# An attention layer and a feed-forward network in one kernel: loads, looks and the flag of the last sequence moved

## The chip, the cores and the metric

The kernel runs on one core of a Trainium2 chip. The metric is the device time of one execution in microseconds. The kernel before was timed three times: 1807.17 us median, 1805.06 lowest, 1808.04 highest. One more execution was profiled; all durations below are from that one.

## The reference, cut to what matters

Eight sequences of 512 rows with 256 columns pass through an attention layer and a gated feed-forward network, each followed by a layer norm:

```
h   = layernorm(x) * ln_scale + ln_bias
c_q, c_kv = h @ w_down_q.T, h @ w_down_kv.T               # 128 columns each
q, k, v   = up-projections of c, 16 heads of 64;  q and k rotated
attn = softmax(q @ k.T / 8);  out = (attn @ v) @ w_out.T + x
x1  = layernorm(x + out)
f   = silu(x1 @ w1.T * s1) * (x1 @ w2.T * s2)             # 1024 columns
f   = gelu(f @ h1.T * sh1);  f = gelu(f @ h2.T * sh2)
out = layernorm(x1 + f @ w3.T * s3)
```

All of it is float32. The kernel splits operands into a high and a low part in a shorter format, and multiplies with both.

## The kernel before, in words

Every engine has its own program, written out in order; semaphores tie them together. First come all eight sequences of attention (`body(b)`), then all eight of the network (`network_seqs`).

**A head.** In a sequence, heads 0 to 15 follow one another. While head h is worked on, TensorE makes the scores of head h+1 (`scores`, L628) in two pairs of banks; VectorE takes their maxima (`maxes`, L871); ScalarE makes exponentials (`exps`, L739). TensorE transposes the exponentials of head h in four pieces (`transposes`, L641); of each piece ScalarE writes the high part (`pt_his`, L748) and VectorE the low part (`pt_los`, L877); TensorE multiplies both with the values (`values`, L654 and L655). ScalarE copies the head's result out (`copy_pv`, L755, L756).

**Work between.** The projections, the transposes of the softmax denominators and the output products use one bank, `ps_m`. Three tables (`PE_PLACES`, `ACT_PLACES`, `DVE_PLACES`) say at which place (0 to 9) of which head each engine does a step. The next step on `ps_m` waits until the one before has been read out (`misc`). In the last sequence there is no next one to prepare: steps for it are left out, and `IN_LAST` puts others in their place. The table turns the steps of the first two pieces of v, at head 9, places 3 and 8 on TensorE, into the transposes of the network's first input, `("x", 0)` and `("x", 1)` (L605). That input, `xf`, is the first sequence's `x1`, loaded from memory.

**SyncE's queue.** SyncE issues all transfers of the stretch in one order. A group of four heads needs 16 moves of q (`moves(b, 0, g)`, L412) and 16 of k (`moves(b, 1, g)`, L415), from the rotated rows `hl` to `q_st` and `k_st`; they wait for GpSimd's low parts. Heads 12 to 15 are group 3. `load_network` loads `xf` of two sequences and the scales; the load for the first sequence waits for the last product of the rotation, since `xf[0]` lies where `rq` was.

**Looks and the flag.** The network has two versions, and which one runs depends on whether any weight has low bits set. Each sequence brings in an eighth of the weights in three chunks (`load_look`, into `xn`, which is free then) and VectorE ORs them into `low_bits` (`look`, L1034). After the last look of the last sequence the bits are masked and reduced (L1040, L1045), TensorE transposes the result (`("flag",)`, L609), VectorE reduces it to one number (L893, L895), and TensorE reads that into a register and branches. The looks stand in `DVE_PLACES`: look 0 at head 6, look 1 at head 15 place 0, look 2 at head 15 place 6. A chunk is loaded when the look before has freed `xn`; the load is in SyncE's queue ahead of the load of the network's weights (`load_weights`, `w_r<-w_dram`), which overlay q, k and v and wait for the last scores and the last values.

**The start of the network.** Per output tile m TensorE fills a bank for the gate and one for the other factor (L1216, four banks in turn); ScalarE applies Silu (L1310), VectorE multiplies. Between the first tiles TensorE does what is left of attention (`tail`): the last transposes of denominators and four output products.

Of the kernel before, what the change touches and what calls it, by code (L numbers as in the profile page):

```python
# [36 lines left out]
NB, S, D = 8, 512, 256  # L37
# [91 lines left out]
OF_NEXT = PROLOGUE + PROLOGUE_LATE  # L129
LN_OF = {1: 1, 2: -1}  # L130

IN_LAST = {("v", 0, 0): ("x", 0), ("v", 1, 0): ("x", 1)}
LAST_USE = [key for places in PE_PLACES for place in places.values() for key in place][-1]

HI_OF_NEXT = 3
# [72 lines left out]
def build(nc, x, w_dn, w_upq, w_upk, w_upv, w_o, ln_sb, rope, wf, s1, s2, sh1, sh2, s3, out):  # L208
    x1_dram = nc.dram_tensor("x1_dram", (NB, P, TT * D), F32, kind="Internal").ap()
    w_dram = nc.dram_tensor("w_dram", (P, WF_COLS), F32, kind="Internal").ap()  # L210
    with ExitStack() as keep:
# [70 lines left out]
            bank_x = two.enter_context(nc.psum_tensor("bank_x", [P, 2, S], F32))  # L282

        ident_built = sem("ident_built")
        loaded = {what: sem(f"{what}_loaded") for what in ("lnsb", "wdn", "cs", "wo")}
        up_loaded = [sem(f"up{i}_loaded") for i in range(3)]
        w_hi_done = sem("w_hi_done")
# [130 lines left out]
        def attention_sync(sp):  # L418
# [69 lines left out]
                sp.dma_start(xn[:].rearrange("p t d -> p (t d)")[:, 0:width],  # L488
                             wf_v[b][:, 1024 * i:1024 * i + width]).then_inc(chunk_loaded, 16)

            def load_network():

                sp.wait_ge(rope_mul, 4 * NG * NB)
                sp.dma_start(xf[0][:], x1_v[0]).then_inc(xf_loaded[0], 16)

                sp.wait_ge(done["c"], 2 * NB)
                sp.dma_start(xf[1][:], x1_v[1]).then_inc(xf_loaded[1], 16)
                for i, s in enumerate((s1, s2, sh1, sh2)):
                    sp.dma_start(sc[:, i, :], s).then_inc(sc_loaded, 16)
                sp.dma_start(s3_sb[:], s3).then_inc(sc_loaded, 16)  # L500

            def body(b, first=False, last=False):
                if not first and not last:

                    sp.wait_ge(chunk_seen, LOOKS * b + 1)
                    load_xn(b + 1)
                moves(b, 1, 1)
                copy_w(b, 0)
                moves(b, 0, 2)
                copy_w(b, 1)  # L510
                moves(b, 1, 2)
                copy_w(b, 2)
                load_look(b, 0, last)
                moves(b, 0, 3)
                moves(b, 1, 3)
                if last:
                    load_network()
                load_look(b, 1, last)
                if not first:
                    store_x1(b - 1)  # L520
                if not last:
                    moves(b + 1, 0, 0)
                if not first:

                    sp.wait_ge(x1_stored, 16 * b)
                    load_xr(b)
                if not last:
                    moves(b + 1, 1, 0)
                load_look(b, 2, last)
                if not last:  # L530
                    moves(b + 1, 0, 1)
# [13 lines left out]


        def attention_tensor(pe):
            before = [None]

            def misc(b, key):  # L550

# [106 lines left out]
            def prologue():  # L658
# [25 lines left out]
                scores(0, 0, 1)  # L684
                before[0] = (0, ("qk", 1, 1, 1))

            def body(b, first=False, last=False):
                if not first:
                    before[0] = (b if LAST_USE in OF_NEXT else b - 1, LAST_USE)
# [11 lines left out]
                for h in range(H):  # L701
                    place(h, 0)
                    next_scores(h, 0)
                    transposes(b, h, 0)
                    place(h, 2)
                    transposes(b, h, 1)
                    place(h, 3)
                    next_scores(h, 1)
                    place(h, 4)
                    transposes(b, h, 2)  # L710
                    place(h, 5)
                    values(b, h, 0)
                    place(h, 6)
                    transposes(b, h, 3)
                    place(h, 7)
                    values(b, h, 1)
                    place(h, 8)
                    values(b, h, 2)
                    place(h, 9)
                    values(b, h, 3)  # L720

            seqs(body, prologue)
            misc(NB - 1, ("flag",))
            last_in_body = before[0]

            def tail(i):
# [1 line left out]
                before[0] = (NB - 1, OF_PREV[i - 1]) if i else last_in_body  # L728
                misc(NB - 1, OF_PREV[i])

            return tail


        def attention_scalar(act):
# [123 lines left out]
                    place(h, 7)  # L858

            def tail():  # L860
                copy_pv(NB - 1, H - 1)

            seqs(body, prologue)
            return tail
# [2 lines left out]
        def attention_vector(dve):  # L867
# [132 lines left out]
            def body(b, first=False, last=False):  # L1000
# [9 lines left out]
                def place(h, i):  # L1010
                    for key, of in keys(DVE_PLACES, h, i, first, last):
                        if key[0] == "ln":
                            norm_piece(b + of, key[1], key[2])
                        elif key[0] == "rinv":
                            rinvs(b, key[1])
                        elif key[0] == "look":
                            look(key[1])
                        else:
                            misc(b + of, key)

# [26 lines left out]
                for h in range(H):  # L1047
# [10 lines left out]
                    place(h, 5)  # L1058
                    pt_los(b, h, 3)
                    place(h, 6)  # L1060

            def tail(i):
                misc(NB - 1, OF_PREV[i])

            seqs(body, prologue)
            misc(NB - 1, ("flag",))
            return tail, ln2


# [110 lines left out]

            sp.wait_ge(stored, 16 * NB)

        def network_tensor(pe, tail):
            def x_in(u, load):

                pe.wait_ge(xf_loaded[u], 16 * load)
# [94 lines left out]
                network_seqs(seq)  # L1281


            pe.wait_ge(flag_steps, 4)
            flag = pe.value_load(general[0:1, 0:1], min_val=0, max_val=1)
            with pe.If(flag < 1):
                network(F32R)
            with pe.If(flag > 0):
# [4 lines left out]
        def network_scalar(act, tail):  # L1293
# [9 lines left out]
            def seq(b, u, load, first=False, last=False):  # L1303
# [27 lines left out]
                for d in range(DT):  # L1331
                    act.wait_ge(y_ready, DT * b + (d + 1))
                    nc.scalar.activation(yT[:, d, :], bank_y[:, d, :], ACT.Copy,
                                         scale=s3_sb[:, d:d + 1]).then_inc(y_copied, 1)

            tail()
            act.wait_ge(sc_loaded, 80)
            network_seqs(seq)

        def network_vector(dve, tail, ln2):  # L1340
# [53 lines left out]

        @block.tensor
        def _(pe):
            network_tensor(pe, attention_tensor(pe))

        @block.scalar
        def _(act):  # L1400
# [54 lines left out]
```

## Time and profile before

| | |
|---|---|
| profiled execution | 1807.18 us |
| its span, first to last instruction | 1805.3 us |
| TensorE busy (PE) | 1720.5 us, 95% |
| ScalarE busy (ACT) | 1229.6 us, 68% |
| VectorE busy (DVE) | 1152.7 us, 64% |
| GpSimd busy (POOL) | 702.7 us, 39% |
| mean granted clock of TensorE | 0.989 |

The engines run at the same time, so their busy times overlap. A granted clock of 1.00 is TensorE's upper level, 2.4 GHz, and 0.50 the lower, 1.2 GHz. Attention fills the time up to about 1130 us, the network the rest. A row of the timeline or the chain begins with the start in microseconds and a duration; `[0.77 <-DVE pt_lo L877]` at its end is the engine's idle time just before and what ended it.

### The profile page before, as it was taken

What the parts mean: (1) busy time and instruction counts of PE and PEld (TensorE: products, weight loads), DVE (VectorE), ACT (ScalarE), POOL (GpSimd) and SP (SyncE); (2) the same over time, 40 slices, a digit from 0 to 9 for tenths busy, and PEclk for the clock granted to TensorE, in tenths of its full rate; (3) what the DMA queues carried; (4) which work ended last, traced back from release to release, by engine and by line L of the source; (5) the groups of instructions that cost most, each with busy time, mean ns of one, the idle gap of its engine ahead of it and who ended that gap; (6) DMA issues with size and microseconds to landing.
All of it is one profiled execution on the core that took longest, in us unless ns stands there. A gap on an engine that the chain in (4) does not pass through costs nothing.

```text
span 1805.3 us, 25238 instructions
## 1 busy us (share of the span) xinstructions
PE 1720.5 (95%) x8513; PEld 1372.1 (76%) x8513; DVE 1152.7 (64%) x2082; ACT 1229.6 (68%) x2494; POOL 702.7 (39%) x500
## 2 busy tenths in 40 slices
PE   5799999999999999999999969999999999999997
PEld 3577777777877877777777847788888888888886
DVE  6787887887887888887887757524143333424142
ACT  3788898898898898898898857434344443434342
POOL 1676776776766766766766730000000000000000
PEclk9999999999999999999999989999999999999999
DMA  6564564464554554554554551500000000000000
GB/s 171 126 139 97 122 149 113 121 146 114 127 139 119 130 133 121 133 135 118 133 138 111 130 136 71 218 13 24 1 24 1 24 1 24 0 24 24 0 13 13
DMA packets 74641, 161.38 MB, mean 89 GB/s; under 512 B 18832, under 2 KB 32400, under 8 KB 73872
## 3 DMA queue, kind: packets, MB, share of 16 engines
q1 hardware_dynamic: 74128, 158.69, 34.5%
q8 instruction: 71, 1.16, 0.3%
q10 hardware_dynamic: 384, 1.05, 0.3%
q14 instruction: 58, 0.48, 0.1%
HBM read 50.61 MB, written 19.92 MB: 39 GB/s over the span
## 4 chain that ended last, share of the span: by engine, by line
PE 66%; SPq 12%; DVE 7%; ACT 6%; POOL 3%; issue 3%; DMA 3%; ACTq 0%; DVEq 0%; POOLq 0%
PE bank L1216 32%; PE ps_s L628 7%; SPq L415 7%; PE ps_t L641 6%; SPq L412 5%; PE ps_m L600 4%; PE ps_v L654 4%; PE ps_v L655 3%; PE bank_y L1216 3%; PE ps_m L587 3%; POOL hl L402 3%; DVE negmax L871 2%; ACT ex L739 2%; DVE pt_lo L877 2%; DMA k_st<-hl 2%
## 5 line engine op out<-in xcount | busy, mean ns | idle before, releaser
L877 DVE TENSOR_TENSOR pt_lo<-ps_t,pt_hi 128x512 fp32r<-128x512 f32 x512 | 339.6, 684 | 50.0 <-ACT pt_hi L748 47.7
L871 DVE TENSOR_REDUCE negmax<-ps_s 128x2 f32<-128x1024 f32 x256 | 311.5, 1217 | 80.9 <-PE ps_s L628 79.7
L739 ACT ACTIVATE ex<-ps_s,negmax 128x512 f32<-128x512 f32 x512 | 347.4, 692 | 0.0
L748 ACT ACTIVATE pt_hi<-ps_t 128x512 fp32r<-128x512 f32 x512 | 290.7, 598 | 64.4 <-PE ps_v L655 36.7
L628 PE MATMUL ps_s<-k_st,q_st 128*128 128x512 f32 x1024 | 292.6, 408 | 6.7 <-DMA k_st<-v_st 5.7
L641 PE MATMUL ps_t<-ident,ex 128*128 128x128 f32 x2048 | 292.8, 273 | 3.6 <-DVE pt_lo L877 3.2
L641 PEld LDWEIGHTS ps_t<-ident,ex 128*128 128x128 f32 x2048 | 245.9, 141 | 65.8 <-DVE pt_lo L877 13.7
L1322 ACT ACTIVATE whole<-bank,sc 128x512 f32<-128x512 f32 x128 | 88.0, 688 | 281.7 <-PE bank L1216 281.7
L654 PE MATMUL ps_v<-pt_hi,v_st 128*128 128x512 f32 x512 | 245.4, 479 | 20.0 <-DVE pt_lo L877 19.2
L1216 PE MATMUL bank<-act_b,w_r 128*128 128x512 f32 x1024 | 233.4, 389 | 0.0
L1216 PE MATMUL bank<-act_a,w_r 128*128 128x512 f32 x1024 | 233.4, 389 | 0.0
L1216 PEld LDWEIGHTS bank<-act_a,w_r 128*128 128x128 f32 x1024 | 192.2, 188 | 39.9
L1216 PEld LDWEIGHTS bank<-act_b,w_r 128*128 128x128 f32 x1024 | 192.2, 188 | 39.9
L628 PEld LDWEIGHTS ps_s<-k_st,q_st 128*128 128x128 f32 x1024 | 186.8, 191 | 44.7 <-issue 9.2
L1349 DVE TENSOR_TENSOR act_a<-whole,act_a 128x512 fp32r<-128x512 f32 x128 | 88.1, 688 | 188.6 <-ACT act_a L1301 187.8
L655 PE MATMUL ps_v<-pt_lo,v_st 128*128 128x512 f32 x512 | 202.7, 396 | 0.0
L385 POOL TENSOR_TENSOR rm<-rq,cs 128x512 f32<-128x512 f32 x122 | 161.5, 1324 | 88.7 <-ACT rq L793 54.8
L402 POOL TENSOR_TENSOR hl<-rm,hl 128x1024 fp32r<-128x1024 f32 x61 | 146.5, 2401 | 114.5 <-ACT hl L771 114.5
L1074 POOL TENSOR_TENSOR ua<-ua,ub 128x512 f32<-128x512 f32 x64 | 82.3, 1286 | 210.8 <-ACT ub L756 210.8
L386 POOL TENSOR_TENSOR rm<-rq,cs 128x512 f32<-128x512 f32 x122 | 158.4, 1298 | 0.0
L654 PEld LDWEIGHTS ps_v<-pt_hi,v_st 128*128 128x128 f32 x512 | 96.9, 189 | 68.3 <-DVE pt_lo L877 61.8
L1349 DVE TENSOR_TENSOR act_b<-whole,act_b 128x512 fp32r<-128x512 f32 x64 | 43.5, 690 | 136.3 <-ACT act_b L1301 136.3
(151 smaller groups left out, 2410.0 us busy)
## 6 DMA issues: line engine op xcount, KB each, us to landing
k_st<-hl SPq DMA_DIRECT2D x496, 128.0 KB, 2.4
q_st<-hl SPq DMA_DIRECT2D x496, 64.0 KB, 2.0
w_dram<-wf SPq DMA_DIRECT2D x16, 512.0 KB, 4.0
xn<-wf SPq DMA_DIRECT2D x16, 512.0 KB, 4.1
w_r<-w_dram SPq DMA_DIRECT2D x2, 4096.0 KB, 19.5
xn<-x SPq DMA_DIRECT2D x8, 512.0 KB, 4.1
xr<-x SPq DMA_DIRECT2D x8, 512.0 KB, 4.0
x_dram<-xr SPq DMA_DIRECT2D x8, 512.0 KB, 2.7
```

Of the source, the lines that this page charges most:

```text
L385: ops.tensor_tensor(rm[:, 2 * e, :], rq[:, e, :], (cos, sin)[e], ALU.mult)
L386: ops.tensor_tensor(rm[:, 2 * e + 1, :], rq[:, e, :], (sin, cos)[e], ALU.mult).then_inc(rope_mul, 1)
L402: ops.tensor_tensor(hl[:, :, 1, :], rm[:, 0:2, :], hl[:, :, 0, :].bitcast(F32), ALU.subtract).then_inc(rope_lo, 1)
L628: ins = nc.tensor.matmul(ps_s[:, t, :], q_st[:, slot, t * P:(t + 1) * P], k_st[:, slot, part, :], start=part == 0, stop=part == 1)
L641: ins = nc.tensor.transpose(ps_t[:, kt % 2, t * P:(t + 1) * P], ex[:, h % 2, t, kt * P:(kt + 1) * P], ident[:])
L654: nc.tensor.matmul(ps_v[:], v_st[:, kt, h, :], pt_hi[:, kt % 2, :], start=kt == 0, stop=False)
L655: nc.tensor.matmul(ps_v[:], v_st[:, kt, h, :], pt_lo[:, kt % 2, :], start=False, stop=kt == TT - 1).then_inc(pv_done, 1)
L739: nc.scalar.activation(ex[:, h % 2, t, :], ps_s[:, t, :], ACT.Exp, bias=negmax[:, h % 2, t:t + 1], accum_out=rsum[:, h, t:t + 1]).then_inc ...
L748: nc.scalar.activation(pt_hi[:, kt % 2, :], ps_t[:, kt % 2, :], ACT.Copy).then_inc(pt_hi_done, 1)
L871: nc.vector.tensor_reduce(negmax[:, h % 2, 2 * pair:2 * pair + 2], ps_s[:, 2 * pair:2 * pair + 2, :], AX.X, ALU.max, negate=True).then_inc ...
L877: nc.vector.tensor_tensor(pt_lo[:, kt % 2, :], ps_t[:, kt % 2, :], pt_hi[:, kt % 2, :].bitcast(F32), ALU.subtract).then_inc(pt_lo_done, 1)
L1216: ins = nc.tensor.matmul(dst, w, xp, start=k + part == 0, stop=k + part == k_tiles)
```

## The change

Five edits, all of which act only where the last sequence is done or the network starts:

- The load of `xf` for the first sequence becomes a function of its own, `load_xf`, issued between the last moves of q and the last moves of k.
- In the last sequence VectorE makes look 1 at the end of head 11 and look 2 at the end of head 14 (`LOOKS_IN_LAST`).
- The flag's step stands in the tables: `IN_LAST` puts it where the last piece of v stands in the other sequences, on TensorE at head 15 place 5, on VectorE at head 15 place 4.
- TensorE reads the flag into its register ahead of the last matmuls with values (`read_flag`); the branch stays where it was.
- ScalarE applies Silu to one column (`silu_tried`) before it copies the last head's result, so the table of Silu is loaded there.

```
-IN_LAST = {("v", 0, 0): ("x", 0), ("v", 1, 0): ("x", 1)}
+IN_LAST = {("v", 0, 0): ("x", 0), ("v", 1, 0): ("x", 1), ("v", 3, 0): ("flag",)}
+LOOKS_IN_LAST = {11: 1, 14: 2}
...
-            def load_network():
+            def load_xf():
 
                 sp.wait_ge(rope_mul, 4 * NG * NB)
                 sp.dma_start(xf[0][:], x1_v[0]).then_inc(xf_loaded[0], 16)
+
+            def load_network():
...
                 moves(b, 0, 3)
+                if last:
+                    load_xf()
                 moves(b, 1, 3)
...
+            def read_flag():
+
+                pe.wait_ge(flag_steps, 4)
+                flag.append(pe.value_load(general[0:1, 0:1], min_val=0, max_val=1))
...
                     place(h, 9)
+                    if last and h == H - 1:
+                        read_flag()
                     values(b, h, 3)
 
             seqs(body, prologue)
-            misc(NB - 1, ("flag",))
...
             def tail():
+
+                nc.scalar.activation(gate[:, 0, 0:1], sc[:, 0, 0:1], ACT.Silu).then_inc(silu_tried, 1)
                 copy_pv(NB - 1, H - 1)
+                act.wait_ge(silu_tried, 1)
...
-                            look(key[1])
+                            if key[1] == 0 or not last:
+                                look(key[1])
...
                     place(h, 6)
+                    if last and h in LOOKS_IN_LAST:
+                        look(LOOKS_IN_LAST[h])
...
-            misc(NB - 1, ("flag",))
             return tail, ln2
...
-            pe.wait_ge(flag_steps, 4)
-            flag = pe.value_load(general[0:1, 0:1], min_val=0, max_val=1)
             with pe.If(flag < 1):
                 network(F32R)
...
+            act.wait_ge(sc_loaded, 80)
             tail()
-            act.wait_ge(sc_loaded, 80)
             network_seqs(seq)
```

SyncE's queue in the last sequence, first before and then changed; `q_st` and `k_st` are the moves of group 3, `xf` the network's input, `sc` its scales:

```order
L412 DMA q_st<-hl 32x512 [waits s_ready,rope_lo]
L412 DMA q_st<-hl 32x512 x15
L415 DMA k_st<-hl 32x1024 [waits s_ready,rope_lo]
L415 DMA k_st<-hl 32x1024 x15
L494 DMA xf<-x_dram 128x1024 [waits rope_mul]
L497 DMA xf<-x_dram 128x1024 [waits c_done]
```

```order
L414 DMA q_st<-hl 32x512 [waits s_ready,rope_lo]
L414 DMA q_st<-hl 32x512 x15
L496 DMA xf<-x_dram 128x1024 [waits rope_mul]
L417 DMA k_st<-hl 32x1024 [waits s_ready,rope_lo]
L417 DMA k_st<-hl 32x1024 x15
L501 DMA xf<-x_dram 128x1024 [waits c_done]
```

The first of the two loads has moved ahead of the 16 moves of k; the second has stayed.

TensorE in head 15 and at the branch; `ps_t` are the transposes of exponentials, `ps_v` the matmuls with values, `low` the flag's reduced bits, `general` its number, `bank` the network's first products. Before:

```order
L654 MATMUL ps_v<-pt_hi,v_st 128x512 [waits pt_lo_done,pv_copied]
L655 MATMUL ps_v<-pt_lo,v_st 128x512
L641 MATMUL ps_t<-ident,ex 128x128 [waits pt_lo_done]
L641 MATMUL ps_t<-ident,ex 128x128 x3
...
L654 MATMUL ps_v<-pt_hi,v_st 128x512 [waits pt_lo_done]
L655 MATMUL ps_v<-pt_lo,v_st 128x512
L609 MATMUL ps_m<-ident,low 1x128 [waits flag_steps,out_done]
L1285 TENSOR_LOAD general [waits flag_steps]
L1285 ISA x2
L1286 COMPARE_AND_BRANCH
L1216 MATMUL bank<-xT,w_r 128x512 [waits xT_lo,wf0_loaded]
```

Changed:

```order
L615 MATMUL ps_m<-ident,low 1x128 [waits flag_steps,out_done]
L660 MATMUL ps_v<-pt_hi,v_st 128x512 [waits pt_lo_done,pv_copied]
L661 MATMUL ps_v<-pt_lo,v_st 128x512
...
L696 TENSOR_LOAD general [waits flag_steps]
L696 ISA x2
L660 MATMUL ps_v<-pt_hi,v_st 128x512 [waits pt_lo_done]
L661 MATMUL ps_v<-pt_lo,v_st 128x512
L1301 COMPARE_AND_BRANCH
L1233 MATMUL bank<-xT,w_r 128x512 [waits xT_lo,wf0_loaded]
```

The transpose of the flag has moved ahead of head 15's first matmul with values, and the read of the register ahead of its last; between the last values and the network's first matmul only the branch is left.

VectorE in heads 14 and 15; `low_bits<-low_bits,xn` are the ORs of a look, `xr` the adds of output products, `whole` the network's first product with the gate. Before:

```order
L877 TENSOR_TENSOR pt_lo<-ps_t,pt_hi 128x512 [waits pt_hi_done] x2
L1034 TENSOR_TENSOR low_bits<-low_bits,xn 128x512 [waits chunk_seen,chunk_loaded]
L1034 TENSOR_TENSOR low_bits<-low_bits,xn 128x512 [waits chunk_seen]
L930 SCALAR_TENSOR_TENSOR xr<-xr,ps_m 128x256 [waits xr_loaded,out_ready]
...
L930 SCALAR_TENSOR_TENSOR xr<-xr,ps_m 128x256 [waits xr_loaded,out_ready]
L877 TENSOR_TENSOR pt_lo<-ps_t,pt_hi 128x512 [waits pt_hi_done] x3
L1034 TENSOR_TENSOR low_bits<-low_bits,xn 128x512 [waits chunk_seen,chunk_loaded]
L1034 TENSOR_TENSOR low_bits<-low_bits,xn 128x256 [waits chunk_seen]
L1040 TENSOR_SCALAR low_bits<-low_bits 128x512 [waits chunk_seen]
L1045 TENSOR_REDUCE low<-low_bits 128x1 [waits c_done,flag_steps]
L893 TENSOR_REDUCE low<-ps_m 1x1 [waits flag_across]
L895 TENSOR_SCALAR general<-low 1x1 [waits flag_steps]
```

Changed:

```order
L892 TENSOR_TENSOR pt_lo<-ps_t,pt_hi 128x512 [waits pt_hi_done] x2
L1050 TENSOR_TENSOR low_bits<-low_bits,xn 128x512 [waits chunk_seen,chunk_loaded]
L1050 TENSOR_TENSOR low_bits<-low_bits,xn 128x256 [waits chunk_seen]
L1056 TENSOR_SCALAR low_bits<-low_bits 128x512 [waits chunk_seen]
L1061 TENSOR_REDUCE low<-low_bits 128x1 [waits c_done,flag_steps]
L945 SCALAR_TENSOR_TENSOR xr<-xr,ps_m 128x256 [waits xr_loaded,out_ready]
...
L945 SCALAR_TENSOR_TENSOR xr<-xr,ps_m 128x256 [waits xr_loaded,out_ready]
L892 TENSOR_TENSOR pt_lo<-ps_t,pt_hi 128x512 [waits pt_hi_done]
L908 TENSOR_REDUCE low<-ps_m 1x1 [waits flag_across]
L910 TENSOR_SCALAR general<-low 1x1 [waits flag_steps]
L892 TENSOR_TENSOR pt_lo<-ps_t,pt_hi 128x512 [waits pt_hi_done] x2
```

Look 2 with its mask and maximum now stands where look 1 stood, and the flag's two steps stand between the second and the third of head 15's subtractions.

## Rows read from the trace of the kernel before

**Rows 1.** TensorE's waits, 1055 to 1180: total us, times, longest.

```profile
PE ps_m L605 <- DMA xf<-x_dram: 11.8, 1, 11.8
```

**Rows 2.** Timeline of SyncE's queue, last sequence: start, us, what, count.

```profile
1044.52 10.84 SPq L412 DMA_DIRECT2D q_st<-hl  x16
1060.34 10.02 SPq L415 DMA_DIRECT2D k_st<-hl  x16
1070.40 0.58 SPq L494 DMA_DIRECT2D xf<-x_dram  x1
...
1122.33 7.75 SPq L473 DMA_DIRECT2D w_r<-w_dram  x5
```

**Rows 3.** The chain that ended last, at the load: start, us, what.

```profile
1070.40 4.89 DMA xf<-x_dram
```

**Rows 4.** Stretches: bounds, length, busy time by engine, granted clock (PEclk), DMA.

```profile
1067.00:1071.00 4.00, 0.00 (x0) 0.00 (x0) 0.00 (x0) 0.00 (x0) 0.00 (x0) 0.50 0.91 201
...
1131.00:1132.70 1.70, 0.11 (x1) 0.00 (x0) 0.42 (x2) 0.00 (x0) 0.81 (x1) 0.50 0.71 308
```

**Rows 5.** Timeline: first scores in heads 9 and 10, sequence 6 and last.

```profile
928.94 1.09 PE L628 MATMUL ps_s<-k_st,q_st 128*128 128x512 f32 x4
...
936.35 1.09 PE L628 MATMUL ps_s<-k_st,q_st 128*128 128x512 f32 x4
...
1061.64 1.08 PE L628 MATMUL ps_s<-k_st,q_st 128*128 128x512 f32 x4
...
1082.87 1.09 PE L628 MATMUL ps_s<-k_st,q_st 128*128 128x512 f32 x4
```

**Rows 6.** Timeline of head 15: start, us, engine, line, operation.

```profile
1120.47 1.41 DVE L1034 TENSOR_TENSOR low_bits<-low_bits,xn 128x512 int32<-128x512 int32 x2
...
1121.80 0.41 DVE L930 SCALAR_TENSOR_TENSOR xr<-xr,ps_m 128x256 f32<-128x256 f32 x1
...
1124.83 0.48 PE L654 MATMUL ps_v<-pt_hi,v_st 128*128 128x512 f32 x1
1124.85 0.41 DVE L930 SCALAR_TENSOR_TENSOR xr<-xr,ps_m 128x256 f32<-128x256 f32 x1
...
1128.52 0.50 PE L654 MATMUL ps_v<-pt_hi,v_st 128*128 128x512 f32 x1 [0.77 <-DVE pt_lo L877]
```

**Rows 7.** The chain that ended last, from the last look to the network.

```profile
1128.38 0.69 DVE low_bits L1034
...
1130.01 0.70 DVE low L1045
...
1131.15 0.29 DVE low L893
1131.62 1.16 issue
1132.78 3.75 PE bank L1216 x8
1136.53 0.85 PE ps_m L594 x4
1137.38 5.74 PE bank L1216 x24
...
1144.85 1.83 PE bank L1216 x8
```

**Rows 8.** Timeline: last rotation product, head 12's first maximum, the last scores.

```profile
1050.25 1.26 POOL L386 TENSOR_TENSOR rm<-rq,cs 128x512 f32<-128x512 f32 x1
...
1098.86 1.22 DVE L871 TENSOR_REDUCE negmax<-ps_s 128x2 f32<-128x1024 f32 x1 [1.75 <-PE ps_s L628]
...
1115.96 1.18 PE L628 MATMUL ps_s<-k_st,q_st 128*128 128x512 f32 x4
```

**Rows 9.** Timeline of ScalarE at the start of the network.

```profile
1129.28 0.59 ACT L755 ACTIVATE ua<-ps_v 64x512 f32<-64x512 f32 x1 [1.55 <-PE ps_v L655]
...
1134.91 1.28 ACT L1310 ACT_TABLE_LOAD   x1 [4.43 <-PE bank L1216]
```

More of the change, by code:

```diff
@@ L284, in build @@
         ident_built = sem("ident_built")
+        silu_tried = sem("silu_tried")
         loaded = {what: sem(f"{what}_loaded") for what in ("lnsb", "wdn", "cs", "wo")}
@@ L547, in attention_tensor @@
         def attention_tensor(pe):
-            before = [None]
+            before, flag = [None], []
             def misc(b, key):
@@ L729, in tail @@
                 misc(NB - 1, OF_PREV[i])
-            return tail
+            return tail, flag[0]
         def attention_scalar(act):
@@ L1181, in network_sync, with network_tensor @@
             sp.wait_ge(stored, 16 * NB)
-        def network_tensor(pe, tail):
+        def network_tensor(pe, tail, flag):
             def x_in(u, load):
@@ L1396, in _ @@
         def _(pe):
-            network_tensor(pe, attention_tensor(pe))
+            network_tensor(pe, *attention_tensor(pe))
         @block.scalar
```

## The prediction

> **What bounds the kernel now.** I read the list of TensorE's waits first. In the last sequence one of them stands out: the transposes that turn the feed-forward input wait 11.8 us, once, for the transfer of `xf` [rows 1]. That is one hole, not a steady state. The queue of SyncE tells why it opens: the 16 moves of q end at 1055.36, the 16 moves of k are issued from 1060.34 to 1070.36, and only then, at 1070.40, comes the load of `xf` [rows 2]; the chain of waits passes through 4.89 us of that load [rows 3]. TensorE would have used it 11.8 us earlier than the 1075.29 at which it is there, at about 1063.5. The reader should also see what follows a hole: at 1067 the granted clock is 0.50, the 1.2 GHz level [rows 4]. So the hole costs more than itself: head 9 of the last sequence takes 1082.87 - 1061.64 = 21.23 us, the same head one sequence earlier 936.35 - 928.94 = 7.41 us [rows 5].
>
> The second place is the change from attention to the feed-forward network. The last matmul with values starts at 1128.52 [rows 6]. VectorE then works through the last look, 1128.38 to 1130.71, the flag goes to TensorE and back, and the network's first matmul starts at 1132.78, after 1.16 us in which nothing shows but TensorE's own issue [rows 7]. Here too the clock has fallen to 0.50 [rows 4], and the first 8 matmuls take 3.75 us where 8 like them take 1.83 later [rows 7].
>
> **The change part by part.**
>
> *The load of `xf` ahead of the last moves of k.* SyncE is idle between 1055.36 and 1060.34 [rows 2], as the moves of k wait for GpSimd. The load has to wait for the last rotation's products only; the last of them ends at 1051.51 [rows 8], so it is issued at 1055.4 and by its 4.89 us lands at about 1060.3, some 3.2 us before TensorE asks. Its issue ends before the moves of k may start, so k is not held up. Head 9 then costs what its twin costs: 21.23 - 7.41 = 13.82 us gained. Bounds: 11.8, the hole alone, if the slow matmuls behind it were covered by other engines; 14.7, as the twin has six matmuls of 512 columns where this head has eight of 128 (2048 columns fewer, at 1.83 / 8 us for 512 some 0.9 us). I take 13.8, the measured twin.
>
> *Look 1 moved from head 15 to the end of head 11.* Two operations, 1.41 us [rows 6]. In front of head 12's first maximum VectorE idles 1.75 us waiting for scores [rows 8], which covers them: I take nothing, and the same below, as added work can't shorten. Without that cover it would be 1.4 us.
>
> *Look 2 moved to the end of head 14, and the flag into head 15.* Look 2 with its mask and maximum is 1130.71 - 1128.38 = 2.33 us [rows 7]; it stands where look 1 stood, 0.92 us longer, ahead of VectorE's add at 1121.80 [rows 6], and TensorE's next product needs the bank which that add empties. The flag's transpose now stands ahead of the first matmul with values, and waits for the add that ends at 1125.26, where that matmul started at 1124.83 [rows 6]: 0.43 us, and the transpose with its way back 1131.15 - 1130.71 = 0.44 [rows 7]. VectorE's two steps on the flag, 0.47 us from 1131.15 to 1131.62 [rows 7], come ahead of two subtractions. All added up this is 2.3 us; none of it would be nothing. Part of it lies beside transposes that run anyway, and VectorE's two steps stand where it waits for ScalarE. I take 1.1 us, about the middle, as a loss.
>
> *The flag read ahead of the last values.* Reading, branching and starting together are the 1.16 us of issue [rows 7]. Read where TensorE idles 0.77 us for VectorE's last subtraction [rows 6], it costs between 0 and 1.16 - 0.77 = 0.4; I take 0, and leave 0.3 of the 1.16 for the branch, which stays behind. The Trainium skill, in Advanced Engine Details and Errata, section Control Flow Timing, gives a compare-and-branch about 108 ns; by that 0.2 us more would be gained. From the start of the last values to the network's first matmul there were 4.26 us; there will be 0.8 (two matmuls, 0.5, and the branch). Gain 3.46, between 2.6 (the whole 1.16 stays) and 3.8 (none of it).
>
> *The clock at that place.* If TensorE no longer stands still there it stays at 2.4 GHz: 8 matmuls 3.75 to 1.83, four transposes 0.85 to half of that, 24 matmuls 5.74 to 3 x 1.83 = 5.49 [rows 7]: 1.92 + 0.42 + 0.25 = 2.59 us. If it falls all the same, nothing.
>
> *Silu's table loaded ahead.* The table load takes 1.28 us, and now stands before the copies of the last head, for which ScalarE waits 1.55 us [rows 9]. That leaves 0.27 for the activation of one column; the nearest row, 0.59 for 512 columns, would make the copies 0.3 us late. TensorE does not wait for the first gate before it has filled four banks (16 matmuls, 3.7 us at 1.83 for 8), so both the gain and such a delay are covered: nothing either way. Were that cover gone, up to 1.28 us would be gained or 0.3 lost. The Trainium skill, in ScalarE: Activation LUTs, section What ACT_TABLE_LOAD costs, counts about 1.38 us of drain on top, 2.66 us in all; by that the copies would be about 1 us late, and the sum the same, as the first gates have more slack than that. No row of the kernel before separates such a drain from the wait around the load.
>
> Sum, against the profiled execution's 1807.18 us (span 1805.3 and 1.9 around it; the median of the runs is 1807.17, so nothing has to be shifted): 13.82 + 3.46 + 2.59 - 1.1 = 18.8, which gives 1788.4 us.
>
> **What is late next.** Behind the hole it is the moves of k for heads 12 to 15. Their last issue ends at 1070.36; with the 4.89 us of the much larger load as an upper bound they are there at 1075.3. Head 10 will start at 1069.05, head 11 at about 1076.5 by the twin's 7.41, and it is at that point that the scores of head 12 are wanted: 1.2 us to spare at worst. At the second place it is the first weights. They took at most 1132.78 - 1122.33 = 10.45 us from their issue [rows 2, 7], and the network will start 2.4 us earlier than 1132.78 as seen from head 15 (3.46 - 1.1), so they must leave by 1120; SyncE held them behind a chunk of the last look, which now leaves heads earlier, so that they wait for the last scores only, which end at 1117.14 [rows 8].
>
> **The rivals.**
> 1. *The end gives next to nothing.* The longer head 15 (2.3), the read not covered (0.4), the branch at its upper price and the clock down as before: 2.6 - 2.3 - 0.4 + 0 = -0.1, so 1793.5 us. For it: VectorE is the engine that TensorE waits for in head 15 and gets the added steps. Against it: the idle between the last values and the network, 4.2 us, goes in any case.
> 2. *The hole moves to the scores of head 12.* If the moves of k land 5.2 us later than the bound, TensorE stands there for 4: about 1792.4, and with a clock that falls over it by the 2 us that head 9 shows (13.82 - 11.8), 1794.4. For it: all 16 are one queue's work, 0.63 us apart, and they no longer have a hole of TensorE's to hide in. Against it: the 1.2 us at a generous bound.
> 3. *The load is not early enough, or not early.* Were the product counter reached only after the moves of k, nothing of the hole would go, and the end alone would give 1802.2. Against it: 1051.51 for the last product [rows 8].
> 4. *Slower.* VectorE takes its work in order, and look 1 at the end of head 11 waits for its chunk, whose load still stands behind the moves of k, six small or equal loads after 1070.4 [rows 2]: with 4.89 us for those and 4.89 for itself it is in place at about 1080.2. VectorE gets there at 1097.11 - 13.8 = 1083.3. Later than that, each microsecond holds the next maximum, ScalarE's exponentials and TensorE; slower than before by more than can be told from none from 18.8 + 3.6 = 22.4 us of standing, that is with a chunk that lands 25.5 us after 1080.2; that would make it 1811. Nothing in the rows points to that.
>
> **How the numbers follow.** Forecast 0.74; rival 1 0.12; rival 2 0.08; rival 3 0.04; rival 4 0.02. The forecast's own bounds: best 14.7 + 3.8 + 2.59 - 0.2 = 20.9, 1786.3; worst without rival 1 about 16, 1791. The range for 8 in 10 runs from 1786 to 1794, into rivals 1 and 2. A difference below 0.2%, 3.6 us, is what a measurement of this kernel can hardly tell from none. Rival 3 alone would still be 4.95 us faster, with the worse end of rival 1 it would be the same; rival 4 is the slower one: 0.95 faster, 0.03 the same, 0.02 slower.
>
> **What would show it.** In the profile of the changed kernel: no wait of TensorE for `xf`, head 9 at 7 to 8 us and a clock of 1.00 through it; no wait at the scores of head 12; the first maximum of head 12 still released by TensorE; head 15 longer by 0.5 to 2 us; the network's first matmul within 1 us behind the last values, its first 8 in 1.8 us. It is wrong if a hole of several microseconds stands at another place, or if the first 8 matmuls take 3.7 us again.

## The result, and the profile after

The changed kernel takes 1788.7 us (median of 4 runs, 1785.84 to 1793.38), the kernel before 1807.61 (4 runs beside it, 1805.06 to 1808.14): 0.9907 of the time, 95% interval 0.9893 to 0.9922. The forecast was 1788.4, in a range from 1786.0 to 1794.0. By the ratio the gain is 16.8 us, between 14.1 and 19.3; the forecast's was 18.8. The profiled execution of the changed kernel took 1789.45 us, span 1787.6, 17.7 less than the 1805.3 before.

The 17.7 us, by marks in TensorE's timeline and in the chain that ended last (first scores in heads 9, 10 and 14 of the last sequence, start of the last matmuls with values, the network's first matmul, the first output product of the tail):

| stretch | before | after | difference |
|---|---|---|---|
| start to head 9 of the last sequence | 1061.64 | 1062.10 | +0.46 |
| head 9 | 21.23 | 8.80 | -12.43 |
| head 10 to the first scores in head 14 | 30.95 | 30.95 | 0 |
| on to the last values (head 15) | 14.70 | 15.07 | +0.37 |
| from there to the network's first matmul | 4.26 | 0.73 | -3.53 |
| first 8 network matmuls, 4 transposes, 24 matmuls | 10.34 | 7.77 | -2.57 |
| the rest of the network | 662.18 | 662.18 | 0 |

TensorE's waits from 1040 to 1180 in the changed kernel (us in total, times, longest) are these three; the 11.8 us for `xf` [rows 1] are not among them:

```profile
PE ps_v L660 <- DVE pt_lo L892: 7.0, 9, 1.8
PE ps_t L647 <- DVE pt_lo L892: 1.3, 2, 1.1
PE ps_m L606 <- DVE xr L945: 0.5, 1, 0.5
```

The queue of SyncE in the same stretch (start, us, what, count). Where [rows 2] had the load of `xf` behind the moves of k, it is now issued at 1055.84, into the queue's idle time:

```profile
1045.26 10.54 SPq L414 DMA_DIRECT2D q_st<-hl  x16
1055.84 0.58 SPq L496 DMA_DIRECT2D xf<-x_dram  x1
1060.80 11.28 SPq L417 DMA_DIRECT2D k_st<-hl  x16
1072.12 0.58 SPq L501 DMA_DIRECT2D xf<-x_dram  x1
...
1105.26 13.22 SPq L475 DMA_DIRECT2D w_r<-w_dram  x5
```

The timeline of TensorE from the last values of head 8 to head 10 and then to the scores of head 12, wanted at 1078.70 without a wait, though the moves of k were issued until 1072.08:

```profile
1060.93 0.50 PE L660 MATMUL ps_v<-pt_hi,v_st 128*128 128x512 f32 x1 [1.78 <-DVE pt_lo L892]
...
1062.10 1.61 PE L634 MATMUL ps_s<-k_st,q_st 128*128 128x512 f32 x4
...
1065.22 0.91 PE L611 MATMUL ps_m<-ident,xf 128*128 128x128 f32 x4
...
1070.90 1.09 PE L634 MATMUL ps_s<-k_st,q_st 128*128 128x512 f32 x4
...
1078.70 1.08 PE L634 MATMUL ps_s<-k_st,q_st 128*128 128x512 f32 x4
```

Head 9 runs from 1062.10 to 1070.90, 8.80 us, and its first four scores take 1.61 us where the others take 1.09. The stretches say why (length, busy time of PE, PEld, DVE, ACT and POOL, then granted clock, DMA share, GB/s):

```profile
1060.00:1062.00 2.00, 1.07 (x4) 0.73 (x5) 1.29 (x2) 1.98 (x6) 0.77 (x1) 1.00 0.06 12
1062.00:1064.00 2.00, 2.00 (x9) 1.51 (x8) 0.88 (x3) 1.19 (x2) 0.00 (x0) 0.60 0.94 205
1064.00:1066.00 2.00, 2.00 (x12) 2.00 (x11) 1.67 (x2) 1.14 (x2) 0.00 (x0) 0.54 0.95 209
1066.00:1071.00 5.00, 4.70 (x27) 3.44 (x26) 4.48 (x10) 4.59 (x13) 0.00 (x0) 1.00 0.71 158
```

The hole is gone, but behind the 1.78 us wait in head 8 the clock was near its 1.2 GHz level from 1062 to 1066. The kernel before waits longer in the same place, 2.07 us, and its clock stays at 1.00:

```profile
1060.48 0.50 PE L654 MATMUL ps_v<-pt_hi,v_st 128*128 128x512 f32 x1 [2.07 <-DVE pt_lo L877]
```

At the other end, VectorE in head 15 shows look 2, the add that TensorE waits for, and the flag between the subtractions (timeline: start, us, engine, line, operation):

```profile
1108.51 1.14 DVE L1050 TENSOR_TENSOR low_bits<-low_bits,xn 128x512 int32<-128x512 int32 x2
...
1110.75 0.41 DVE L945 SCALAR_TENSOR_TENSOR xr<-xr,ps_m 128x256 f32<-128x256 f32 x1
...
1114.18 0.27 DVE L908 TENSOR_REDUCE low<-ps_m 1x1 f32<-1x128 f32 x1
1114.49 0.14 DVE L910 TENSOR_SCALAR general<-low 1x1 int32<-1x1 f32 x1
```

And the chain that ended last, over the same place as [rows 7]:

```profile
1116.92 0.50 PE ps_v L660
1117.42 0.23 PE ps_v L661
1117.65 1.84 PE bank L1233 x8
1119.49 0.44 PE ps_m L600 x4
1119.93 5.49 PE bank L1233 x24
```

The 1.16 us of issue, the last look and the flag are out of the chain; the network's first matmul follows the last values without idle time, the clock is 1.00 there, and the first 8 take 1.84 us instead of 3.75.

### The profile page after: what moved, and what is told of

The parts are those of the page before. It is cut to its first block, busy times and chain, and to the rows that moved or that the text cites. A ratio compares the mean times of both kernels' runs of the same rounds, so it can differ in the third digit from the quotient of the medians.

```text
span 1787.6 us, 25239 instructions
## 1 busy us (share of the span) xinstructions
PE 1716.7 (96%) x8513; PEld 1370.1 (77%) x8513; DVE 1151.9 (64%) x2082; ACT 1229.9 (69%) x2495; POOL 702.9 (39%) x500
## 3 DMA queue, kind: packets, MB, share of 16 engines
q8 instruction: 71, 1.16, 0.3%
## 4 chain that ended last, share of the span: by engine, by line
PE 66%; SPq 11%; ACT 7%; DVE 7%; POOL 3%; issue 3%; DMA 3%; ACTq 0%; DVEq 0%; POOLq 0%
PE bank L1233 32%; SPq L417 7%; PE ps_s L634 7%; PE ps_t L647 6%; PE ps_m L606 4%; SPq L414 4%; PE ps_v L660 4%; PE bank_y L1233 3%; PE ps_v L661 3%; PE ps_m L593 3%; POOL hl L404 3%; ACT ex L751 2%; DVE negmax L886 2%; DMA k_st<-hl 2%; DVE pt_lo L892 2%
```

## The experiments

### The two halves apart

`e1_load_alone` is the kernel before with only the load moved; `e2_end_alone` is the changed kernel with only the load put back.

```
             moves(b, 0, 3)
+            if last:
+                load_xf()
             moves(b, 1, 3)
```

> The kernel before with one edit: the load of xf for the first sequence stands ahead of the last moves of k. Theory (two independent gains that add up): no wait of TensorE for xf, head 9 of the last sequence at 7.4 to 8.8 us instead of 21.23, so 12.4 to 13.8 us less than before, about 1794 to 1795; the end as before, 14.6 us from the start of the last values to the first output product of the tail. Rival (the load is only a part of the hole, and without the other edits it comes back at the scores of head 12 or at the flag): less than 8 us gained, above 1799.5.

> The changed kernel with the load of xf put back behind the last moves of k; looks, flag, early read and Silu as changed. Theory (two independent gains): the hole of 11.8 us is back, head 9 at about 21 us; from the start of the last values to the first output product of the tail 8.5 us instead of 14.6, head 15 longer by 0.3 to 1.1, so 5 to 6 us less than before, 1801.6 to 1802.6. Rival (the end only gains because the earlier part of the sequence has become dense): less than 2 us gained, above 1805.6.

Measured: the load alone 1792.35 us, 0.9936 [0.9922, 0.9949] of before; the end alone 1798.9 us, 0.9971 [0.9962, 0.998] (the kernel before took 1804.19 beside them). Head 9 takes 7.18 us with the load alone; "the end", as the stretch from the first scores in head 14 to the first output product of the tail is called from here on, takes 28.32 (29.30 before). With the end alone the hole is back, 10.5 us here, and head 9 takes 19.31, while the end takes the changed kernel's 23.57. TensorE's waits and chain with the end alone:

```profile
PE ps_m L610 <- DMA xf<-x_dram: 10.5, 1, 10.5
...
1126.93 0.23 PE ps_v L660
1127.16 1.83 PE bank L1232 x8
```

So neither half needs the other: 0.64% and 0.29% add up to 0.93%, what the change gives as a whole, each within about 0.1%. About two thirds is the load: 11.5 us by its ratio, between 9.2 and 14.1.

### The clock at the end

`e11_busy_end` is the kernel before with seven extra matmuls behind the last values, while it waits for the look. Their results are overwritten. Nothing else comes earlier.

```
                 elif what == "flag":
+                    for _ in range(7):
+                        nc.tensor.matmul(ps, wqk_hi[:, 0, 0:P], c_hi[:, 0, :], start=True, stop=True)
                     pe.wait_ge(flag_steps, 2)
```

> The kernel before with 7 extra matmuls of 512 columns (7 x 0.229 = 1.6 us) in the bank ps_m behind the last values, where TensorE stands still until the flag's reduced bits are there; what they write is overwritten. Nothing else is changed. Theory (of what the end gains, some 2.5 us is the clock and the rest the standstill): the network's first matmul starts as late behind the last values as in the kernel before, about 4.3 us, but its first 8 take 1.84 to 2.1 us instead of 3.75, and the way from head 14's first scores to the first output product of the tail is 26.6 to 27.2 us instead of 29.3. Rival (the 1.2 us of reading the flag bring the clock down by themselves): first 8 matmuls 3.4 to 3.8 us, 28.3 to 29.3 us.

Measured: 1804.45 us, 0.9987 [0.9978, 0.9996]. The chain that ended last:

```profile
1130.12 1.21 issue
1131.32 2.06 PE bank L1218 x8
1133.38 0.44 PE ps_m L594 x4
1133.82 5.50 PE bank L1218 x24
```

The first matmul is as late as before (18.92 us behind head 14's scores, 18.96 before), the 1.21 us of issue are still there, and yet the end takes 26.92 instead of 29.30: 2.38 us, by the clock alone, which is 1.00 from 1126 on. In the time it is 0.13% (2.3 us, between 0.7 and 4.0), so this term of the sum is real by both measures.

### The flag's steps and its read

`e12_flag_behind` keeps the looks where the change puts them, but makes the flag and reads it behind the last values. `e6_late_read` moves the read alone.

```
                     place(h, 9)
+                    values(b, h, 3)
                     if last and h == H - 1:
+                        misc(b, ("flag",))
                         read_flag()
-                    values(b, h, 3)
```

> The changed kernel with the flag's step and its read back behind the last values, as in the kernel before; looks, Silu and the load of xf as changed. Theory (the flag's way to VectorE and back, 0.3 + 0.8 us, and the read, 0.4 us, then stand alone): the network's first matmul 1.5 to 1.9 us behind the end of the last values, head 15 shorter by about 0.4 us; from head 14's first scores to the first output product of the tail 24.7 to 25.1 us instead of 23.57, the clock at 1.00. Rival (this standstill is enough for the clock to fall): first 8 matmuls 3 us or more, 26.5 us or more.

Measured: 1794.04 us, 0.9923 [0.9909, 0.9936]; the end takes 27.18, 3.61 us longer than in the changed kernel. Its chain, and the stretches there:

```profile
1119.57 1.19 issue
1120.76 3.65 PE bank L1235 x8
1124.41 0.44 PE ps_m L600 x4
```

```profile
1118.00:1120.00 2.00, 0.84 (x3) 0.38 (x3) 0.59 (x3) 1.94 (x4) 0.00 (x0) 1.00 1.18 508
1120.00:1122.00 2.00, 1.24 (x3) 1.08 (x4) 0.00 (x0) 0.19 (x1) 1.27 (x1) 0.70 1.18 508
1122.00:1124.00 2.00, 2.00 (x6) 1.52 (x6) 0.00 (x0) 0.69 (x1) 0.00 (x0) 0.50 0.65 279
```

The standstill is 1.8 us, as the theory said, but the clock fell behind it, and 8 matmuls took 3.65 us: the rival was right. Half of these 3.61 us is the clock. The time points the same way (0.16% more than the changed kernel), though the intervals overlap. The length of the standstill is not all: in `e11_busy_end` TensorE stands still for 1.7 us behind its extra matmuls, nearly as long, and its clock stays at 1.00. Whether that comes from the matmuls ahead of it or differs from run to run is not shown, as there is one profile of each.

```
                     place(h, 9)
+                    values(b, h, 3)
                     if last and h == H - 1:
                         read_flag()
-                    values(b, h, 3)
```

> The changed kernel with the flag read into the register behind the last matmuls with values instead of ahead of them; looks and the flag's steps as changed. Theory (the 1.16 us of issue are mostly the read, and the clock fell through the longer standstill, not through these): the network's first matmul 0.9 to 1.2 us later behind the last values, its first 8 matmuls in 1.84 us, so about 1 us slower than the changed kernel. Rival 1 (the read costs the same wherever it stands): as the changed kernel. Rival 2 (a microsecond of standstill is enough to bring the clock down): first 8 matmuls in 3.4 to 3.7 us, 2.5 to 3.5 us slower than the changed kernel.

Measured: 1788.21 us, 0.9903 [0.9887, 0.992]; the end takes 24.22, 0.65 us longer than in the changed kernel, too little for the time to show. TensorE's timeline:

```profile
1116.36 0.40 PE L661 MATMUL ps_v<-pt_lo,v_st 128*128 128x512 f32 x1
1117.18 1.16 PE L1233 MATMUL bank<-xT,w_r 128*128 128x512 f32 x4 [0.42 <-issue]
```

With the semaphore long reached, a read and a branch behind the last values leave 0.42 us of idle, not the 0.9 to 1.2 expected, and the clock stays at 1.00. Where the rest of the 1.16 us of [rows 7] goes is not shown: it may be the flag's way from VectorE to TensorE, or part of the read lies beside the last matmuls here.

### Look 2 and the flag elsewhere

`e9_look_12` puts look 2 at the end of head 12; `e13_flag_14` moves the flag's steps on top of that into head 14.

```
-LOOKS_IN_LAST = {11: 1, 14: 2}
+LOOKS_IN_LAST = {11: 1, 12: 2}
```

> The changed kernel with look 2 at the end of head 12 instead of head 14. Theory (at the end of head 14 look 2 holds the add of an output product by 0.5 us, which lengthens head 15 by 0.35 us): no wait of TensorE for that add, head 15 shorter by 0.3 to 0.5 us; at head 13 VectorE's idle time of 1.75 us takes 1.75 of look 2's 2.3 us and the rest, 0.6 us, comes back there: the same as the changed kernel within 0.4 us. Rival (head 13 has slack beyond that idle time): 0.4 us or more faster, head 13 as long as before.

Measured: 1788.27 us, 0.9901 [0.9884, 0.9918]. The end takes 23.21, 0.36 us less, and TensorE's 0.5 us wait for the add is gone, as expected. The 0.6 us that were to come back do not: head 13 stays at 8.91, as the rival had it. The time can't tell this kernel from the changed one.

```
-IN_LAST = {..., ("v", 3, 0): ("flag",)}
+IN_LAST = {..., ("qk", 1, 0, 1): ("flag",)}
 ...
+                    if last and h == 14:
+                        misc(b, ("flag",))
                     pt_los(b, h, 2)
```

> The changed kernel with look 2 at the end of head 12 and the flag's step in head 14 (TensorE place 5, VectorE place 4) instead of head 15; the read stays ahead of the last values. Theory (head 15 is a chain of TensorE, ScalarE and VectorE without other work, so what stands in it lengthens it; head 14 has other work to hide it): from head 14's first scores to the first output product of the tail 22.7 to 23.0 us instead of 23.57, of which 0.36 by look 2; the shortest end of all kernels here. Rival (the flag's step costs in head 14 what it costs in head 15): 23.2 us, as with look 2 moved alone.

Measured: 1788.09 us, 0.9895 [0.988, 0.991]. The end takes 23.68, 0.47 longer than with look 2 at head 12 alone, so the theory falls: the flag costs no less in head 14. A new wait stands in TensorE's list there:

```profile
PE ps_m L606 <- DVE low L908: 0.2, 1, 0.2
```

### Silu's table

`e5_no_silu` takes the single activation ahead of the last copies out again.

```
-                nc.scalar.activation(gate[:, 0, 0:1], sc[:, 0, 0:1], ACT.Silu).then_inc(silu_tried, 1)
                 copy_pv(NB - 1, H - 1)
-                act.wait_ge(silu_tried, 1)
```

> The changed kernel without the activation of one column ahead of the last copies, so that Silu's table is loaded again where the network's first gate is made. Theory (the first gates have slack: TensorE fills four banks before it needs one): ScalarE's first gate 1.3 to 1.9 us later, no wait of TensorE in the network's first 32 matmuls, time as the changed kernel within 0.5 us. Rival (the table load is on the path): 1.3 us slower than the changed kernel, with a wait of TensorE for the gate at the ninth to seventeenth matmul.

Measured: 1787.8 us, 0.9899 [0.9882, 0.9916]; the end takes 23.55 (23.57). ScalarE in this kernel:

```profile
1118.27 1.28 ACT L1323 ACT_TABLE_LOAD   x1
1119.56 1.34 ACT L1323 ACTIVATE gate<-bank,sc 128x512 f32<-128x512 f32 x2
```

The load is back in front of the first gate and nobody on TensorE waits for it: this part of the change is worth nothing that the trace or the time shows.

### The clock behind the hole, and in head 8

`e4_busy_hole` is the kernel before with 48 extra matmuls in the hole; their results are overwritten.

```
                 elif what == "x":
+                    if key[1] == 0:
+                        for _ in range(48):
+                            nc.tensor.matmul(ps, wqk_hi[:, 0, 0:P], c_hi[:, 0, :], start=True, stop=True)
                     pe.wait_ge(xf_loaded[0], 16)
```

> The kernel before with 48 extra matmuls of 512 columns (48 x 0.229 = 11.0 us) in the bank ps_m right ahead of the wait for xf, so that TensorE works through the hole; what they write is overwritten. Nothing else is changed. Theory (the hole costs its 11.8 us and about 2 us more through the clock): the granted clock stays at 1.00 from 1064 to 1080, head 9 takes 19 to 19.5 us instead of 21.23, about 1805.5. Rival (the slow matmuls behind the hole are covered by ScalarE and VectorE): head 9 at 21 us with the clock at 1.00, time as before, 1807.6.

Measured: 1803.64 us, 1.0002 [0.9993, 1.0011]. In the trace the clock holds through hole and head:

```profile
1059.00:1070.00 11.00, 10.87 (x48) 8.63 (x46) 1.53 (x3) 0.63 (x2) 0.00 (x0) 1.00 0.83 201
1070.00:1076.00 6.00, 5.12 (x28) 3.88 (x29) 3.72 (x8) 4.42 (x12) 0.00 (x0) 1.00 0.55 170
```

From the arrival of `xf` to the end of head 9 it takes 5.42 us, against 7.45 before, 6.89 with the end alone and 7.28 in the run with the busy end: 1.5 to 2.0 us by the clock. The time shows none of it, and its interval leaves a gain of 1.3 us at most. In its profile 1.56 us came back in the network's rest (663.74), 0.9 of them one wait that the other traces lack, and why is open:

```profile
PE bank_x L1204 <- issue: 0.9, 1, 0.9
```

So the clock's price behind the hole is seen in the traces alone, and the time does not bear out all of it.

`e3_again` runs the changed kernel once more, to see whether the clock's fall in head 8 belongs to it.

> The changed kernel, unaltered, once more, for a second profile and for the spread of its times. Theory (the extra 1.4 us of head 9 against its twin come from a fall of the clock that a run has or hasn't): a second profile may show head 9 at 7.4 us with a granted clock of 1.00, and then a span some 1.4 us shorter; median 1787 to 1790. Rival (the extra is a wait for other engines, the same in each run): head 9 at 8.8 us again with the clock at 1.00 or not.

Measured: 1786.38 us (1783.07 to 1787.6), 0.9905 [0.989, 0.992]. Head 9 takes 8.27 us. The clock fell again, a little earlier against the heads, so that head 8 pays a part:

```profile
1058.00:1060.00 2.00, 2.00 (x5) 1.58 (x6) 0.63 (x2) 1.18 (x4) 0.00 (x0) 0.50 0.89 197
1060.00:1062.00 2.00, 2.00 (x13) 1.73 (x12) 1.23 (x1) 0.77 (x3) 0.00 (x0) 0.72 0.89 197
```

Two profiles would have made it a feature of the kernel; those of its variants do not bear that out. Over the versions with the load moved, other than the one with ScalarE's work behind (below), it fell here in four profiles (the changed kernel twice, look 2 at head 12, the flag behind), where heads 8 and 9 take 17.5 to 18.1 us together, and not in five (load alone, no Silu, late read, flag in head 14, the busy head 8 below), where they take 15.3 to 16.2: means 17.74 and 15.75. Ahead of the four falls TensorE's wait in head 8 was 1.78, 2.10, 2.44 and 2.13 us; in the five it was 1.25, 2.11, 1.71, 1.64 and, with extra matmuls in it, 0.32. So the longer waits are followed by a fall more often, but the length alone does not decide. The run without Silu stood 2.11 us and kept its clock (stretches as above):

```profile
1060.00:1062.00 2.00, 0.14 (x1) 0.14 (x2) 0.90 (x3) 2.00 (x5) 1.69 (x1) 1.00 0.00 0
1062.00:1064.00 2.00, 2.00 (x9) 1.39 (x10) 1.03 (x3) 1.67 (x6) 0.00 (x0) 1.00 0.59 127
```

In the two profiles of the changed kernel the slow matmuls begin 1.2 and 0.6 us behind the end of that wait. The Trainium skill, in TensorE: Matmul & The Clock Gate, section What's actually happening, says of the clock's rise at the start of a kernel that its moment differs between runs of one kernel; the fall does the like in these two. That one kernel loses its clock here in one execution and keeps it in another is not shown, as the changed kernel's two profiles both lost it.

Two attempts to get rid of that wait. `e8_hi_later` moves ScalarE's work on the last of k behind head 8; `e14_busy_8` has look 2 at head 12 and five extra matmuls in the wait, whose results are overwritten.

```
-                            rope_his(b + of, key[1], key[2])
+                            if not (last and key == ("hi", 1, 3)):
+                                rope_his(b + of, key[1], key[2])
 ...
                     place(h, 6)
+                    if last and h == 8:
+                        rope_his(b, 1, 3)
```

> The changed kernel with ScalarE's high part of the last k (which waits 1.2 to 1.5 us for the moves of q) put, in the last sequence only, behind the four copies of head 8's transposes instead of ahead of the exponentials. Theory (that wait on ScalarE makes TensorE's wait of 1.8 us in head 8, and this wait brings the clock down in some runs): TensorE's wait in head 8 below 1 us, clock 1.00 through heads 8 and 9, heads 8 and 9 together 14.3 to 15.3 us instead of 17.5, so 1 to 3 us faster than the changed kernel; the moves of k about 2 us later, and no wait at the scores of head 12. Rival (the moves of k are then too late): the wait in head 8 is gone, but TensorE waits 1 us or more at the scores of head 12 and the time is the same or longer.

Measured: 1787.54 us, 0.9899 [0.9883, 0.9916]. In head 8 the theory holds: TensorE's longest wait there is 0.92 us instead of 1.78, and the clock is 1.00 through heads 8 and 9. They take 15.98 together, as in runs whose clock holds there and not the 14.3 to 15.3 expected, and the time shows no gain. In this profile the clock fell earlier, behind a wait of 1.88 us in head 6, ahead of the work that was moved; heads 6 and 7 take 10.55 and 8.80 us, where the changed kernel takes 8.92 and 7.53:

```profile
1043.79 0.50 PE L660 MATMUL ps_v<-pt_hi,v_st 128*128 128x512 f32 x1 [1.88 <-DVE pt_lo L895]
...
1061.44 0.50 PE L660 MATMUL ps_v<-pt_hi,v_st 128*128 128x512 f32 x1 [0.92 <-DVE pt_lo L895]
```

Such a fall in head 6 does not need the change: `e11_busy_end`, whose attention is the kernel before's, waits 1.77 us there, and its clock is 0.51 from 1044 to 1046. The moves of k now leave 4 us later, and the scores of head 12 still don't wait:

```profile
1064.65 11.37 SPq L417 DMA_DIRECT2D k_st<-hl  x16
```

```
                     values(b, h, 1)
+                    if last and h == 8:
+                        pe.wait_ge(done["rb"], nth(b, ("rb", 3)))
+                        for _ in range(5):
+                            nc.tensor.matmul(ps_m[:], wqk_hi[:, 0, 0:P], c_hi[:, 0, :], start=True, stop=True)
```

> The changed kernel with look 2 at the end of head 12 and, in head 8 of the last sequence, 5 extra matmuls of 512 columns (1.15 us) in the free bank ps_m ahead of the third matmul with values, where TensorE waits about 2 us; what they write is overwritten. Theory (in some runs the clock falls at that wait and heads 8 and 9 then cost 17.5 to 18.1 us together instead of 15.3 to 16.2): the clock stays at 1.00 through heads 8 and 9, which take 15.3 to 16.4 us; from head 14's first scores to the first output product of the tail 23.2 us; 0.5 to 2.5 us faster than the changed kernel, which is at the edge of what the times can tell. Rival (the fall has nothing to do with the wait): heads 8 and 9 at 17 us or more with a clock below 1.00 in them.

Measured: 1788.48 us, 0.989 [0.9873, 0.9906]. The clock is 1.00 through heads 8 and 9 (8.64 and 7.18 us) and the end takes 23.21. But four other profiles show the same without any extra matmul, so one trace proves nothing, and the time is that of the changed kernel. None of the versions meant to better the changed kernel can be told from it in time.

## Why the prediction was right, and where not

The total was right to 0.3 us, but that closeness is luck in part. In the profile the terms come to 17.7 us instead of 18.8: 1.39 less in head 9, 0.46 lost ahead of it, 0.73 more in head 15. The profiled execution is one of four that lie between 1785.84 and 1793.38 us.

- **Head 9.** Forecast 7.41 us, measured 8.80 in the profile. The hole went as described (the load at 1055.84 for a forecast 1055.4, no wait for `xf`). The step that failed is the clock "of 1.00 through it": the twin's duration was taken as if the standstill in head 8 were free, and behind it the clock fell. The term of 13.82 came to 12.43. In the five profiles above whose clock holds there, the head takes 7.17 to 7.18, near the twin. The other side of the term was mis-sized too: 21.23 us came from one profile, and with the same hole the end alone and the busy end took 19.31 and 19.30, with waits of 10.5 and 10.1 us for `xf`. By time the load alone gave 11.5 us (9.2 to 14.1).
- **Look 1.** Nothing, as forecast: heads 10 to 13 take 30.95 us before and after, and head 12's first maximum is still released by TensorE, with 0.43 of VectorE's 1.75 us of idle left.
- **Look 2 and the flag in head 15.** Forecast a loss of 1.1, measured 0.37. It is TensorE's wait for the add: with look 2 at head 12 that wait goes and 0.36 comes back. With look 2 out of the way head 15 takes 14.71, the 14.70 of before, so the flag's steps cost nothing there that shows.
- **The flag read early.** The gap went from 4.26 to 0.73, a gain of 3.53 for 3.46. Within it one piece was mis-sized: a late read costs 0.65 us, where the prediction put 0.86 of the 1.16 on it (0.42 is idle, the rest the first 8 matmuls, 2.08 for 1.84), and the branch, at 0.3, leaves no idle at all. The Trainium skill's 108 ns for a compare-and-branch (Advanced Engine Details and Errata, section Control Flow Timing) is nearer to that than the 0.3, though no row here shows the branch by itself.
- **The clock at the end.** Forecast 2.59, measured 2.57, and 2.38 by the busy end alone. This was tied to the standstill going; in the run with the flag behind, 1.8 us of it were enough to lose it, while the busy end kept its clock over 1.7.
- **Silu.** Nothing, as forecast. The one column takes 0.20 us, so the copies are not late. The load starts 0.01 us behind ScalarE's last work and the next activation 0.02 us behind the load (below); the 1.38 us of drain that the Trainium skill counts on top (ScalarE: Activation LUTs, section What ACT_TABLE_LOAD costs) are not in these rows.
- **What would be late next.** The moves of k had 1.2 us to spare by a bound. Issued 1.7 us later than before, and 5.7 in the run with ScalarE's work behind, they still held up nothing. The bound of 4.89 us was loose: a move of k lands 2.4 us behind its issue in the median, 3.6 at most in the changed kernel, so rival 2 was far off. The first weights were no wait either.
- **Not in the sum.** 0.46 us went lost ahead of head 9. It is well within what profiles of these kernels differ by there anyway (head 8 of the last sequence starts between 1048.9 and 1056.1); why they do is open.

ScalarE at the change to the network, in the changed kernel (timeline):

```profile
1115.55 0.60 ACT L760 ACTIVATE pt_hi<-ps_t 128x512 fp32r<-128x512 f32 x1 [0.33 <-PE ps_v L661]
1116.16 1.28 ACT L874 ACT_TABLE_LOAD   x1
1117.46 0.20 ACT L874 ACTIVATE gate<-sc 128x1 f32<-128x1 f32 x1
1117.69 0.59 ACT L767 ACTIVATE ua<-ps_v 64x512 f32<-64x512 f32 x1
```

## What to carry to other kernels

Look along each DMA queue for a transfer that stands behind a burst which itself waits for something: a load that is ready earlier belongs into that wait, and here that was worth two thirds of the gain. Make a decision that ends a stage (a flag, a branch) while the stage still has work for the engine that reads it, as a standstill of 2 us can be paid again in the clock behind it. And take a twin's duration only with the standstill ahead of it: if that has a chance of dropping the clock, the chance belongs into the term.

## What the runs showed of the hardware beside this

- Behind waits of about 2 us the clock fell in some profiles and not in others of nearly the same kernel: after 1.78 us in the changed kernel, not after 2.11 in the run without Silu or 2.07 in the kernel before. The price was 2.0 us a time in the traces (17.74 against 15.75 over heads 8 and 9), spread over some 4 us of slow matmuls.
- With seven matmuls whose results are overwritten put into the standstill at the end, the clock stayed up over the 1.7 us that were left of it, and 2.3 us of time (0.7 to 4.0) were saved in a kernel whose network started no earlier.
- The 16 issues of k's moves take 11.28 us in the changed kernel and 10.02 before [rows 2]. One of the 16 makes the difference: it takes 1.83 us, where the median is 0.59. All eleven profiles in which TensorE works while these moves are issued have one such issue, of 1.47 to 2.03 us; the three with the hole have none above 0.60. It is not the load of `xf` ahead of them, as the busy hole has no load there and one issue of 1.75. What lengthens that one issue is open.
